# Cross attention: both key products of a batch's first chunk stand ahead of the shift of the batch in front

**Profile.** The page is one execution under the profiler, slowest core; times in us unless marked ns, Lnnn a source line. Parts: engine busy times, 40 slices in busy tenths (PEclk is TensorE's granted clock), DMA queues, the critical chain, the costliest instruction groups (busy, mean ns, idle before and its releaser), DMA issues. The chain is left out here.

```text
span 1418.8 us, 35940 instructions
## 1 busy us (share of the span) xinstructions
PE 1318.5 (93%) x14426; PEld 1134.4 (80%) x14426; DVE 966.5 (68%) x2482; ACT 848.6 (60%) x1562; POOL 633.2 (45%) x502
## 2 busy tenths in 40 slices
PE   6889999999999999999999967758979999999997
PEld 5578988898898889888988846646868888888885
DVE  7466676667757776777677425325978888888887
ACT  4357767767777777677777736655634444444442
POOL 2624343443334333433342014332147776777764
PEclk9989999999999999999999968768989999999998
DMA  4423323233323333232222241000011011110000
GB/s 128 121 50 81 79 75 80 74 78 79 83 72 79 77 78 77 61 99 77 63 74 63 56 171 62 2 1 1 1 60 61 1 60 60 60 38 23 1 1 30
DMA packets 70293, 86.47 MB, mean 61 GB/s; under 512 B 18304, under 2 KB 56944, under 8 KB 68848
## 3 DMA queue, kind: packets, MB, share of 16 engines
q1 hardware_dynamic: 70128, 84.18, 21.4%
HBM read 54.78 MB, written 3.15 MB: 41 GB/s over the span
## 5 line engine op out<-in xcount | busy, mean ns | idle before, releaser
L458 ACT ACTIVATE pT<-ps,mcols 128x512 f32<-128x512 f32 (+1 forms) x416 | 309.1, 775 | 94.1 <-PE ps L391 56.6
L514 POOL TENSOR_TENSOR cL<-ctx,cH 128x512 fp32r<-128x512 f32 (+1 forms) x64 | 122.9, 1921 | 441.1 <-ACT cH L417 359.3
L470 DVE TENSOR_TENSOR kHL<-ps,kHL 64x512 fp32r<-64x512 f32 (+2 forms) x256 | 146.7, 573 | 191.0 <-ACT kHL L430 186.5
L477 DVE CUSTOM_DVE_ANT_0 ps<-ps,mneg 128x512 f32<-128x512 f32 (+1 forms) x384 | 231.9, 650 | 33.7 <-PE ps L354 31.3
L390 PE MATMUL ps<-qh,kHL 128*128 128x256 f32 (+1 forms) x832 | 218.9, 286 | 0.1
L391 PE MATMUL ps<-q,k 128*128 128x256 f32 (+1 forms) x832 | 214.5, 281 | 0.0
L354 PE MATMUL ps<-kHL,qh 128*128 128x512 f32 (+2 forms) x512 | 174.7, 374 | 8.8 <-issue 5.2
L1498 ACT ACTIVATE f_part<-late_ps,f_gate 128x256 f32<-128x256 f32 x256 | 107.4, 471 | 112.1 <-PE late_ps L1608 112.1
L1457 POOL TENSOR_TENSOR f_acc<-f_acc,f_part 128x512 f32<-128x512 f32 x128 | 165.4, 1292 | 14.5 <-ACT f_part L1498 14.5
L1515 DVE SCALAR_TENSOR_TENSOR f_vh<-late_ps,f_gate,f_vh 128x128 f32<-128x128 f32 x448 | 157.2, 351 | 21.0 <-PE late_ps L1580 0.8
L390 PEld LDWEIGHTS ps<-qh,kHL 128*128 128x128 f32 (+1 forms) x832 | 153.7, 185 | 8.1 <-ACT pT L458 1.6
(11 more groups left out here) (201 smaller groups left out, 2923.9 us busy)
## 6 DMA issues: line engine op xcount, KB each, us to landing
k<-kHL SPq DMA_DIRECT2D x192, 128.0 KB, 2.4
ctx<-in_ctxT SPq DMA_DIRECT2D x32, 512.0 KB, 4.5
vraw<-in_vw SPq DMA_DIRECT2D x8, 1024.0 KB, 5.1
oraw<-in_ow SPq DMA_DIRECT2D x8, 1024.0 KB, 7.1
ctx<-in_ctxT SPq DMA_DIRECT2D x16, 321.0 KB, 4.0
ctx<-in_ctxT SPq DMA_DIRECT2D x16, 256.0 KB, 4.2
m<-in_mask SPq DMA_DIRECT2D x16, 200.1 KB, 4.1
q_store<-pT SPq DMA_DIRECT2D x2, 1024.0 KB, 4.9
```

The costliest lines, as they stand in the source:

```text
L458: act.activation(pT[0:kw, g % PTR, c], psS[0:kw, u % 3, :], ACT.Exp, bias=s["mcols"][0:kw, 1, t, b:b + 1], scale=s["mcols"][0:kw, 0, t, b: ...
L470: v.tensor_tensor(kHL[par][other, 2 * i + g, k0:k0 + w], bank(n)[rows, 0:w], kHL[par][rows, 2 * i + g, k0:k0 + w].bitcast(F32), ALU.subtra ...
L477: v.tensor_tensor_reduce(bank(n)[:, 0:w], bank(n)[:, 0:w], bias, 1.0, -3e38, ALU.add, ALU.max, mx[:, par, i, c:c + 1]).then_inc(maxed, 1)
```

**Starting point.**

| what | value |
| --- | --- |
| time, median of 3 runs | 1417.17 us (1416.85 to 1420.74) |
| profiled execution, its own time | 1420.67 us |
| span of the profiled execution | 1418.8 us |
| PE busy in the span | 1318.5 us (93%) |
| PE weight loads busy | 1134.4 us (80%) |
| DVE, ACT, POOL busy | 966.5, 848.6, 633.2 us |
| exponential on ACT (L458), mean of one | 775 ns |
| copy of half a K on ACT (L430), mean of one | 498 ns |
| subtraction of half a K on DVE (L470), mean of one | 573 ns |
| maximum on DVE (L477), mean of one | 650 ns |

**Reference program.**

```python
q = (dst @ Wq.T).reshape(B, T_q, H, D_K)
k = (src @ Wk.T).reshape(B, T_k, H, D_K)
v = (src @ Wv.T).reshape(B, T_k, H, D_K)
scores = jnp.einsum('bqhd,bkhd->bhqk', q, k)
scores = scores + rel_bias[:, rp_bucket][None]
scores = jnp.where(mask, scores, -1000000000.0)
attn = jax.nn.softmax(scores, axis=-1)
out = jnp.einsum('bhqk,bkhd->bqhd', attn, v).reshape(B, T_q, H * D_K)
return out @ Wo.T
...
x = x + _L0_xattn_ref(ctx_1024, _layernorm(x), mask, Wq, Wk, Wv, Wo, rel_bias)
x = x + _L0_attn_ref(_layernorm(x), W_attn, W_proj)
x = x + _L0_ffn_ref(_layernorm(x), q_w, k_w, v_w, o_w, sel_v_w, sel_o_w, route_scale)
```

**Change tried.** In the list of uses of batch j, the second key product of chunk 0 goes from behind the first two maxima to right behind the first key product, and the two shift products of batch j - 1 follow it. The shift of batch j no longer ends the list of batch j, but for the last batch. The lead no longer ends with the shift of batch 0.

```diff
     def uses_of(j):
         for c in range(NC):
             yield (j, c, "K", 0), 1.3
+            if c == 0:
+                yield (j, c, "K", 1), 1.3
+                yield from (((j - 1, 0, "S", i), 0.6) for i in range(2))
             yield (j, c, "V", 0), 1.0
             yield from (((j, c, "A", p), 0.8) for p in range(2))
-            yield (j, c, "K", 1), 1.3
+            if c:
+                yield (j, c, "K", 1), 1.3
             yield from (((j, c, "A", p), 0.8) for p in range(2, 4))
             if len(CHUNKS[c]) > 2:
                 yield (j, c, "V", 1), 1.0
             yield from (((j, c, "A", p), 0.8) for p in range(4, PAIRS))
-        yield from (((j, 0, "S", i), 0.6) for i in range(2))
+        if j == B - 1:
+            yield from (((j, 0, "S", i), 0.6) for i in range(2))
...
     lead = (MASK + projections(0) + NEARK + projections(1)[:1] + TURN[0] + projections(1)[1:] + NEARQ + QUERY[0]
-            + projections(2) + TURN[1] + mixed(QUERY[1], maxima(0)) + mixed(projections(3), maxima(1)) + maxima(2) + maxima(3)
-            + [(0, 0, "S", i) for i in range(2)])
+            + projections(2) + TURN[1] + mixed(QUERY[1], maxima(0)) + mixed(projections(3), maxima(1)) + maxima(2) + maxima(3))
```

**After the run.** Run time went up by 2.6%.

The changed kernel takes 1455.26 us (median of 6 runs, 1454.99 to 1459.04) against 1418.68 us for the kernel before, measured beside it: ratio 1.0263, 95% interval 1.0249 to 1.0277. It is 36.6 us slower. The prediction was 1415 us, between 1409 and 1421.

What follows compares the result with a forecast made beforehand. The prediction took TensorE to bound the stretch in which the change acts, so only its waits could be gained. Its terms summed as 1417.2 - 1.5 - 3.8 + 3.5 = 1415.4 us; it forecast 1415 us, between 1409 and 1421.

Steps and rivals of the forecast that it cites:

- TensorE bounds the stretch: Steady stretch of 65 us: TensorE is busy for 64.42 us, so the change can gain only its waits, about 0.6 us.
- The end of the lead: Before the first shift: both key products of batch 1 fill TensorE's idle time of 1.48 us, minus 1.5 us.
- The wait for the copy of a value product: Steady part: a key product's wait for a bank ScalarE still copies, once in each of 14 batches, goes; minus 3.8 us.
- a new wait of 0.25 us: Slot of key tile 1: copies queue behind an exponential waiting for VectorE's near bias, in 14 batches; plus 3.5 us.
- at worst 0.7 us: Same slot: wait of a copy pair and subtraction beyond the covering product, in each of 14 batches; plus 9.8 us.
- the case of "slower": Whole kernel: new wait at plus 9.8 us, without the 3.8 us gain, gives 1425 us; slower by over 0.3%: chance 0.15.

**Why the prediction was wrong.**

The main cause of the 36.6 us: the shift now stands at the front of each batch's list and takes 1.2 shares there, and that moves the first key product of chunk 1 by one slot, into the slot of key tile 1. There ScalarE copies it only behind an exponential that waits for VectorE, and TensorE, which has only one value product to do meanwhile, stands still for 2.16 us in each of 13 batches and 1.29 us in the last. With that one key product (and two maxima ahead of it) put back a slot the kernel took 1410.05 us in place of 1455.26. The new order itself is a gain: with all later work left in its old slots it took 1407.91 us, 10.7 us under the kernel before. The loss from the placing is thus about 47 us, and it hid a gain of about 11.

Point by point:

- *TensorE bounds the stretch, and only its waits can be won, about 0.6 us in 65 us.* Near the mark for the gain: with the new order alone a steady batch of 48 us is 0.57 us shorter. It says nothing of what can be lost.
- *The end of the lead, minus 1.5 us.* About right for the order alone. With the old slots restored the row reduction of batch 1 starts 1.84 us earlier than before (122.56 against 124.40 us), 0.57 us of which is the gain of any batch. In the changed kernel itself it starts at 124.45 us: TensorE's granted clock is 0.50 there from 86.0 to 89.4 us, where it was 1.00 before.
- *The wait for the copy of a value product goes, minus 3.8 us.* It does go in the changed kernel, and by the move of slots, as forecast: with the old slots restored it is back, at 3.9 us. But another wait came in its place, which I had at nothing: the first approximate-score product of chunk 2 now waits a little under 0.3 us in each batch, 4.0 us in all.
- *A wait that I did not count goes.* Both key products stand ahead of all maxima, so the fifth approximate-score product of chunk 0 no longer waits for the second of them. That wait was listed, 2.5 us in 14 times, with no releaser named, and I passed over it; without it TensorE is through that place 0.49 us sooner in each batch.
- *The first key product of chunk 1 comes into the slot of tile 1 and brings a new wait of 0.25 us in 14 batches, plus 3.5 us; at worst 0.7 us, 1425 us in all.* This is the step that failed, and it failed in size: the mechanism was named. The wait is 2.16 us in 13 batches and 1.29 us in the last, 29.4 us in place of 3.5. The 0.25 us came with no working; the 0.7 us was the eviction alone (copies and subtraction, less the product that covers them), and I thought of one exponential ahead of it. In truth a maximum of chunk 0 falls into the same slot ahead of the key product and pushes it behind the second exponential, and that one stands behind two near biases, a copy and a maximum on VectorE. In the last batch that maximum is in the slot in front, the copies follow the first exponential, and the wait is the 1.29 us. Moving only the copies ahead of the second exponential cuts the wait to 0.91 us and gives 1419.87 us; leaving the near bias of that tile out cuts it to 0.75 us and gives 1417.39 us.
- *What a wait costs.* I priced a wait at its own length. Moving the copies ahead saves 1.25 us of it in a batch, and the batch gains more than that. In 8 of the 13 batches TensorE's clock halves behind the long wait, which costs 1.54 us on the mean. In the other 5 VectorE's work for the denominator, late by as much, meets a GpSimd instruction and takes 2.5 in place of 0.85 us, and TensorE loses 1.09 us on the mean waiting for the maxima behind it. So a wait that was 1.25 us longer cost 2.3 us or 2.8 us a batch.

The estimate for the case of "slower", 1425 us, was short for the same two reasons, the size of the wait and its price, and the chance of 0.15 that it got followed from it.

**What to carry to other kernels.**

Where work is dealt over slots by shares, moving one item moves all that stands behind it: list the slots before and after, and look for a producer that has come to stand behind a gated instruction in the list of the engine that evicts it. When an eviction is sized, walk the whole list of that engine up to it, with what each entry waits for, and not only the eviction's own length. An order and its placing can be tried apart: giving the moved item no share kept the gain of this order and dropped its loss. Where a longer wait costs more than its length, compare the two traces product by product behind it: here that showed two causes, each in batches of its own, which a mean over all batches would mix.

**What the runs showed of the hardware.**

- A multiplication of VectorE with both inputs in SBUF (128x256, L494) took 0.42 us when GpSimd was idle (at 843.60 us of the changed kernel) and 2.51 us, until 0.28 us behind GpSimd's end, when it started 0.15 us after a GpSimd instruction of 2.38 us; its median over a run was 2.26 us in the changed kernel and 0.85 us with ScalarE's copies moved ahead of the second exponential, where (at 237.15 us) it started 0.57 us before the end of a GpSimd instruction and ended 0.28 us behind that end. The Trainium skill, "SBUF — State Buffer", section "SBUF: two separate sides", says that such a VectorE operation and a GpSimd one exclude each other for a whole instruction on the port pair that they share, and that the one that starts first keeps it; these rows agree.
- TensorE's granted clock stood at full speed through gaps of 0.92 us and shorter in the steady part, and in 8 of 13 batches it fell to half (1.2 GHz) behind a gap of 2.16 us, for about 3 us of work; the other 5 gaps of the same length, and the one of 1.29 us in the last batch, left it at full speed. Near the start, too, the length alone does not decide: behind a gap of 1.38 us that ended at 85.46 us of the changed kernel the clock was at half from 86.0 to 89.4 us, and behind one of 1.61 us that ended at 85.93 us of the kernel before it stayed full. What tells these from those is open.
